# Projection blocks of 24 rows, three neighbouring tokens per partition, rows normalised in place

### What does this kernel compute?

```python
def conv(act):                                  # act = layernorm(x) over the channels
    x = layernorm(act) * ln_g + ln_b
    m = mask[..., None]
    left  = m * (x @ Wl + bl) * sigmoid(x @ Wgl + bgl)
    right = m * (x @ Wr + br) * sigmoid(x @ Wgr + bgr)
    gate  = sigmoid(x @ Wg + bg)
    out = einsum('bikc,bjkc->bijc', left, right)
    return (layernorm(out) * cg + cb) @ Wo * gate + bo * gate

x = x + conv(layernorm(x))
t = x.reshape(1, 384 * 384, 128)
t = t + ffn(layernorm(t))     # 64 experts, each takes its 8 best tokens
```

### Which lines change?

The block grows from 16 to 24 rows, so there are 16 blocks and not 24, and `stage` and `xin` grow by half. The separate tile `xn` goes: ScalarE and GpSimd write the normalised row over `xin`, and a load waits until the rows that it overwrites have been kept. Tile t of a row now holds tokens 3p+t where it held 128t+p, so that the load and the store of `normal_scratch` have one run of 3 x 128 channels per partition and row; the mask is transposed in the same order. `normal_scratch` is laid out in the order of tokens, and `finish_rows` reads it back in its own order, in runs of 128 channels. The loads of `xin` run 8 pairs of rows ahead and not 6.

```diff
-IB = 16
+IB = 24
-    xn_d = nc.dram_tensor("normal_scratch", [HALF, P, 2, T, C], F32).ap()
+    xn_d = nc.dram_tensor("normal_scratch", [HALF, 2, N, C], F32).ap()
+    x_threes = x.rearrange("a i (p t) c -> (a i) p t c", t=T)
...
-                    last = pe.transpose(ps_m[t % 2][:, r * P:(r + 1) * P], mask_raw[:, r, t * P:(t + 1) * P], ident[:])
+                    last = pe.transpose(ps_m[t % 2][:, r * P:(r + 1) * P], mask_raw[:, r, t::T], ident[:])
...
-        xn = sb("xn", [P, U, T, C])
...
-            def load(pair, k):
-                after(sp, xT_done, pair * 2 + (2 - U))
-                sp.dma_start(xin[:, 2 * k:2 * k + 2, :].rearrange("p r (t c) -> p (r t) c", t=T),
-                             x_rows[bass.ds(pair * 2, 2)].rearrange("r p t c -> p (r t) c")).then_inc(x_loaded[k], 16)
+            def load(pair, k, turn):
+                after(sp, xn_kept[k], turn * 16)
+                sp.dma_start(xin[:, 2 * k:2 * k + 2, :],
+                             x_threes[bass.ds(pair * 2, 2)].rearrange("r p t c -> p r (t c)")).then_inc(x_loaded[k], 16)
             PAIRS = IB // 2
-            AHEAD = 6
+            AHEAD = PAIRS - 4
...
-                sp.dma_start(xn_d[bass.ds(pair, 1)].rearrange("n p r t c -> p (n r t c)"),
-                             xn[:, 2 * j:2 * j + 2].rearrange("p r t c -> p (r t c)")).then_inc(xn_kept[j], 16)
+                sp.dma_start(xn_d[bass.ds(pair, 1)].rearrange("n r (p t) c -> p (n r) (t c)", t=T),
+                             xin[:, 2 * j:2 * j + 2, :]).then_inc(xn_kept[j], 16)
...
-                after(pool, xT_done, row.number(2 - U))
-                after(pool, xn_kept[k // 2], row.q * 16)
...
-                pool.tensor_scalar(xn[:, k + 1, T - 1, :], xin[:, k + 1, (T - 1) * C:T * C],
+                pool.tensor_scalar(xin[:, k + 1, (T - 1) * C:T * C], xin[:, k + 1, (T - 1) * C:T * C],
...
-                    last = pe.transpose(ps_x[k % 2][:, t * P:(t + 1) * P], xn[:, k, t, :], ident[:])
+                    last = pe.transpose(ps_x[k % 2][:, t * P:(t + 1) * P], xin[:, k, t * C:(t + 1) * C], ident[:])
...
-                after(act, xT_done, row.number(1 - U))
-                after(act, xn_kept[k // 2], row.q * 16)
-                    last = act.activation(xn[:, k, t, :], xin[:, k, t * C:(t + 1) * C], ACT.Identity,
+                    last = act.activation(xin[:, k, t * C:(t + 1) * C], xin[:, k, t * C:(t + 1) * C], ACT.Identity,
...
-                sp.dma_start(xn[:, pair.k % XN].rearrange("p h t c -> p (h t c)"),
-                             xn_d[bass.ds(pair.number(), 1)].rearrange("n p h t c -> p (n h t c)")
+                sp.dma_start(xn[:, pair.k % XN].rearrange("p h t c -> p (h t) c"),
+                             xn_d[bass.ds(pair.number(), 1)].rearrange("n h (t p) c -> p (n h t) c", t=T)
```

More of the change, by code:

```diff
@@ L125, in mk_metaformer @@
                     gate_w, gate_b)
-            project(nc, tensors, x_rows, sides_d, xn_d, ident, w_hi, w_lo, mask_T)
+            project(nc, tensors, x_threes, sides_d, xn_d, ident, w_hi, w_lo, mask_T)
         multiply(nc, tensors, sides_d, prod_d)
@@ L302, in half_scale, with project @@
     pool.drain()
-def project(nc, tensors, x_rows, sides_d, xn_d, ident, w_hi, w_lo, mask_T):
+def project(nc, tensors, x_threes, sides_d, xn_d, ident, w_hi, w_lo, mask_T):
     U = IB
@@ L366, in block_of_rows @@
                     if not isinstance(b, int) or b * PAIRS + j + AHEAD < N // 2:
-                        load(b * PAIRS + j + AHEAD, (j + AHEAD) % PAIRS)
+                        load(b * PAIRS + j + AHEAD, (j + AHEAD) % PAIRS, b + (j + AHEAD) // PAIRS)
                     if j < 2 * T and (not isinstance(b, int) or b > 0):
@@ L373, in _ @@
             for pair in range(AHEAD):
-                load(pair, pair)
+                load(pair, pair, 0)
             for b in range(2):
```

### What did one profiled run look like?

The page is one execution under the profiler, slowest core; times in us unless marked ns, Lnnn a source line. Parts: engine busy times, 40 slices in busy tenths (PEclk is TensorE's granted clock), DMA queues, the critical chain, the costliest instruction groups (busy, mean ns, idle before and its releaser), DMA issues. The chain is left out here.

```text
span 3139.8 us, 76991 instructions
## 1 busy us (share of the span) xinstructions
PE 2777.1 (88%) x17591; PEld 2307.8 (74%) x17591; DVE 2568.4 (82%) x7522; ACT 2089.4 (67%) x4903; POOL 1896.0 (60%) x4090
## 2 busy tenths in 40 slices
PE   6999999999996699999997888888888888888835
PEld 4777777777775699999997777777777777777713
DVE  5999999999995577777776888888898888888952
ACT  5999999999995455555553666666666666666620
POOL 4777777777773000000004888888888888888860
PEclk8999999999998899999999999999999999999957
DMA  4999999999999999999987977777777777777636
GB/s 124 305 318 316 317 315 316 316 316 317 316 317 275 346 356 361 361 358 361 361 330 269 305 228 234 228 233 227 234 227 234 229 232 228 233 227 233 186 126 230
DMA packets 916815, 867.03 MB, mean 276 GB/s; under 512 B 26054, under 2 KB 814028, under 8 KB 904460
## 3 DMA queue, kind: packets, MB, share of 16 engines
q1 hardware_dynamic: 865036, 790.22, 78.8%
q10 hardware_dynamic: 51200, 75.51, 6.4%
q0 software_dynamic: 512, 0.53, 0.1%
HBM read 487.99 MB, written 377.75 MB: 276 GB/s over the span
## 5 line engine op out<-in xcount | busy, mean ns | idle before, releaser
L421 DVE SCALAR_TENSOR_TENSOR stage<-ps_w,mask_T,gates 128x256 f32 (+1 forms) x1152 | 501.9, 479 | 70.1 <-ACT gates L528 55.1
L489 PE MATMUL ps_w<-w_hi,xT_hi 128*128 128x512 f32 x1152 | 506.6, 440 | 0.4 <-DVE xT_lo L408 0.4
L630 DVE TENSOR_TENSOR lo<-raw,hi 128x1152 fp32r<-128x1152 f32 x256 | 336.3, 1355 | 203.7 <-ACT hi L598 118.9
L598 ACT ACTIVATE hi<-raw 128x1152 fp32r (+1 forms) x256 | 304.7, 1241 | 282.1 <-PE ps_p L666 232.0
L301 POOL TENSOR_TENSOR small<-small,minus_half 128x12 f32<-128x12 f32 x196 | 446.5, 2278 | 28.4 <-issue 0.9
L490 PE MATMUL ps_w<-w_lo,xT_hi 128*128 128x512 f32 x1152 | 455.5, 395 | 0.0
L491 PE MATMUL ps_w<-w_hi,xT_lo 128*128 128x512 f32 x1152 | 455.1, 395 | 0.0
L528 ACT ACTIVATE gates<-ps_w 128x256 f32<-128x256 f32 x1152 | 402.8, 381 | 75.5 <-PE ps_w L491 56.8
L662 PE MATMUL ps_p<-hi 128*128 128x384 f32 x1152 | 393.7, 342 | 62.0 <-DVE lo L630 57.7
L793 POOL MEMSET minus_half<- 128x12 f32 x1 | 0.1, 108 | 697.5 <-POOLq L548 697.5
L513 ACT ACTIVATE xn<-xin,small 128x128 f32<-128x128 f32 x960 | 409.0, 490 | 9.8 <-POOL small L456 9.8
(11 more groups left out here) (174 smaller groups left out, 6388.4 us busy)
## 6 DMA issues: line engine op xcount, KB each, us to landing
sides_scratch<-stage SPq DMA_DIRECT2D x144, 1024.0 KB, 7.1
raw<-sides_scratch SPq DMA_DIRECT2D x96, 1536.0 KB, 8.4
xin<-in_x_dram SPq DMA_DIRECT2D x192, 384.0 KB, 4.9
normal_scratch<-xn SPq DMA_DIRECT2D x192, 384.0 KB, 6.7
product_scratch<-prod ACTq DMA_DIRECT2D x128, 576.0 KB, 8.4
prodT<-product_scratch SPq DMA_DIRECT2D x192, 384.0 KB, 4.3
x<-in_x_dram SPq DMA_DIRECT2D x192, 384.0 KB, 4.8
xn<-normal_scratch SPq DMA_DIRECT2D x192, 384.0 KB, 3.8
```

The source lines that it names most:

```text
L421: dve.scalar_tensor_tensor(stage[:, bass.ds(buf, 1), t, :, :, ii // 2, :, ii % 2].rearrange("p b s g c -> p (b s g) c"), ps_w[tile][:, 0:2 ...
L489: pe.matmul(dst[:], hi[:, at], w_hi[:], start=True, stop=False)
```

### What were the times without the change?

| what | before |
|---|---|
| time, median of 3 | 3143.87 us |
| profiled execution, its own time | 3141.93 us |
| span of that execution | 3139.8 us |
| TensorE (PE) busy, whole span | 2777.1 us, 88% |
| VectorE (DVE) | 2568.4 us, 82% |
| ScalarE (ACT) | 2089.4 us, 67% |
| GpSimd (POOL) | 1896.0 us, 60% |
| DMA moved | 867.03 MB, mean 276 GB/s |
| one `sides_scratch` store, issue to landing | 1024.0 KB, 7.1 us, 144 of them |
| one `xin` load | 384.0 KB, 4.9 us, 192 of them |
| one `normal_scratch` store | 384.0 KB, 6.7 us, 192 of them |
| one `normal_scratch` load in `finish_rows` | 384.0 KB, 3.8 us, 192 of them |

### What was predicted before the run?

TensorE, busy throughout at full clock, was taken to bound the projections, not DMA. The last store's 8 us, less 1.5 for written-out rows and 1.5 for first loads, gave 5 us more: 3149 us, range 3133 to 3161.

### Faster or slower?

The edit cost 2.2% of the run time.

The changed kernel took 3212.16 us, the median of 4 runs (3209.26 to 3215.91), against 3145.19 us for the kernel before. The ratio is 1.0215, with a 95% interval of 1.0198 to 1.0233: it is about 67 us slower. The profiled execution has a span of 3213.8 us, 74.0 us more than that of before.

The account below looks back on a forecast made before the run.

Parts of the forecast that it names:

- The pace of the rows: In the projections: TensorE, busy all the time at full clock, sets the pace, not DMA, so the loop keeps it.
- Rows written out run faster, 1.5 us less: First and last blocks of the projections: sixteen more rows written out, each about 0.1 us faster than in the loop.
- The last store: End of the projections, engines standing: last block grows from 6.3 to 9.4 MB, stored at 317 GB/s, 8 us more.
- Less DMA load in the projections pays little: In the projections: longer runs in loads and block stores lower the DMA share, which pays little; no time counted.
- Quicker first loads: Start of the kernel: the first loads come quicker, which may give 1.5 us less.
- Nothing counted for the later stages: `multiply` reads the same long runs; the last large stage reads kept rows in shorter runs, DMA at 0.75; 0 us.
- The strongest way to a slower end: Block stores: they keep 282 GB/s and bursts of nine megabytes delay loads now and then, giving about 3157 us.

### Why was the prediction wrong?

It forecast 3149 us, 5 us more than before, with a range up to 3161; the kernel took 3212.

**The pace of the rows: the step that failed.** The prediction held that TensorE sets the pace of the projections, that the same instructions work on the same data, and that the loop therefore keeps its pace; writing out 16 more rows was even counted as a gain of 1.5 us. It looked at what the loop does and not at how much code it has. A block of 24 rows makes VectorE's loop body 390 instructions long where it was 262, and the body no longer stays loaded: at each of the returns to its start VectorE waits about 2.2 us for code, while its operands lie ready. In 700 us of the loop the trace has 56 fetches of code, before the change none. **This is the main cause of the slowdown: `project` went from 957.0 to 1007.2 us, 50 of the 74 us between the two profiled spans.** It was shown by shortening that body to 354 instructions from the same start, with the rest of the change in place: 2 fetches are left, `project` takes 957.3 us, and the kernel 3170 us. The same 354 instructions begun 63 places earlier are fetched again, and that kernel takes 3202 us. The loads waited for the kept rows as long in the kernel that keeps its full pace (32.4 us in those 700) as in the changed one (31.2), so these waits are not the cause.

The price of one return is 3.9 us in the mean, from 63.6 us for 24 rows in the changed kernel (264 rows in 700 us) and 59.7 us from one return to the next in the trace of the shortened one. VectorE's stand is 2.2 us of that. A second part is TensorE's clock, but not at every return: TensorE stands for about 2.2 us each time, and after 7 of the 11 stands the granted clock goes to 0.50, its lower level, for some 3 us, in which a matmul takes 0.63 us and not 0.40. The turns of the loop after which it fell took 64.1 to 64.6 us, the other four 62.6 to 62.9, so a fall costs about 1.6 us, or 1.0 us for each return in the mean. Some 0.7 us of each return are left. VectorE has 16 more stops of at most 0.5 us there, 6.9 us together, which the kernel before lacks; that they are this rest is not shown, and their cause is open. The loop has 13 turns, so 12 returns; at 3.9 us they are 47 of the 50 us that `project` lost.

**Rows written out run faster, 1.5 us less: too high, and not seen.** The prediction compared 51 or 52 TensorE instructions in windows of 10 us with 48.3 as the mean of a long one. Windows of 10 us count the instructions at both of their edges, and within the loop, between 500 and 620 us, they hold 50 to 52 too. In the trace of before a row that is written out takes TensorE 2.44 to 2.45 us and one in the loop 2.48 to 2.49: 0.04 us less and not 0.1. With the fetches gone, `project` took 957.3 us against 957.0 before, so no gain is left to see.

**The last store: right.** The prediction said that nothing runs while the last block is stored and loaded again, that the block grows by half, and that its longer runs would reach 317 GB/s and cost 8 us more. With the changed kernel the stores ran at 320 to 323 GB/s, and the stand between the two stages grew from 54.2 to 61.5 us, by 7.3.

**Less DMA load in the projections pays little: right.** The DMA share there fell from 1.04 to 0.94 in the kernel whose VectorE loop was shortened, at the same pace of the rows.

**Quicker first loads, counted with 1.5 us less: not seen.** The first transpose of `project` came at 37.6 us and before at 35.5. Among the changed kernel and its six variants with VectorE's code moved or shortened it came between 34.8 and 37.7 us, so neither number is an effect of the loads.

**Nothing counted for the later stages: too low.** `finish_rows`, the last large stage, took 1337.9 us before and 1342.8 to 1345.6 in the traces of these seven kernels, 5 to 8 us more. The kept normalised rows are read back there in shorter runs, DMA share is 0.77 and not 0.75, and their load takes 4.0 us and not 3.8; that this is the cause was not tried. `multiply` took 627.0 us before and 626.5 to 639.1 in those seven, with the same code and the same reads. The traces don't say why it varies, and with one trace of before it can't be said whether the change has a part in it. With the longer last store, these two are where the kernel with the shortened loop still loses against the one before (3170 against 3149 us in the same session).

**The strongest way to a slower end** was put at 3157 us, from slow stores and delayed loads. The stores did not stay at 282 GB/s, and with the code fetches gone the rows kept their full pace, so the bursts of nine megabytes delayed no row.

### What carries over to other kernels?

When a change lengthens the body of a loop, count its instructions on each engine: a body that just fits costs nothing, and one that just doesn't costs at every return, whatever the data do. Here that was shown for VectorE: 354 instructions from one place ran at the full pace, and from another they were fetched again at every return. A stop of an engine whose operands are ready, once per turn of the loop, together with packets of the kind "instruction" in the DMA view, is how it looks; the releaser that a profile names for such a stop is inferred and can be wrong, so check its time against the operand that is really read. Shortening the body by a few redundant waits is worth trying before the larger block is given up: here 36 instructions less, with fills ahead that kept the loop at its place, brought the kernel from 3212 to 3170 us, still 0.6% above the time before the change, and without the fills to 3202. A smaller number of rows per turn on that one engine is another way, not tried here.

### What did the runs show of the hardware?

The code of VectorE's loop was fetched in pieces of 8.2 KB (56 packets, 0.46 MB in 700 us, and 2 packets where that code alone was shortened). Beside the shortened body, four more kernels moved the full body of 390 instructions by putting 24, 96, 160 or 256 tiny fills into VectorE's preparation. From the pace of the packets a piece is about 128 instructions, and one piece was fetched ahead of the work. A body lying in three pieces stayed loaded (262 instructions before the change, 354 from one of the two places); a body lying in four did not (354 from the other place, 390 from all five).

Where the edges lie was inferred from the second stop of the kernel with 96 fills, and the start of the last packet ahead of each return agrees. That packet starts 3.2 us ahead of the return without fills and with 256, mostly 7.0 to 7.3 us with 24 fills and 8.2 with 160. At 390 instructions in 60 us these are about 21, 46 and 53 instructions between the last edge and the end of the body: 24 fills move the end by 25, 160 fills by 32, which is 160 less 128, and 256 fills not at all. With 96 fills, where the second stop disturbs the pace, it is 15.3 to 17.0 us, some 105 instructions in place of 117.

The Trainium skill, page "Runtime: NRT & Kernel Launch", section "Instruction fetch mechanics", says that a taken branch to code outside what is held waits for a fetch; the trace agrees, with 2.2 us at each return. It gives 32 KiB for most engines in blocks of 16 KiB, which are 256 instructions. Four packets of 8.2 KB, three of body and one ahead, agree with the 32 KiB. The blocks differ: no place of edges 256 instructions apart puts all six bodies that were fetched again into three blocks and the 354 instructions that stayed into two, so the measurement decides for pieces half as long on VectorE. Another queue of the same kind, q8, has packets of 16.4 KB (31 in the whole changed kernel, 0.51 MB); which engine it serves the trace doesn't say.

The place of the code alone moved the total by 62 us. Fills that took 2.5 us in an idle stretch of the preparation (96 of them) made it 3252.5 us, and 24 of them 3190.84 us. With 24 VectorE stops once at each return, with 96 twice, as an edge then lies 16 instructions behind the start of its body.

TensorE's granted clock went to 0.50 after stands of about 2.2 us, but not after all of them: in the changed kernel after 8 of the 12 returns, in the kernel with 24 fills, with stands as long, after 4 of 12. Part of the difference between those two kernels, 3212.16 and 3190.84 us, is this. What decides it was not tried.
